# Alignment and FP4 feed-forward on eight cores: order of the second tile's steps, and codes masked in their copy

## What was changed

At the switch from recurrence to path, and in every chunk of eight rows that holds masked groups, the mask goes into the ACTIVATE that copies the codes out of PSUM. The very last group is masked on VectorE, and the other two of the last full chunk stay with `after`. Two edge transfers whose results nobody reads are left out, and ScalarE's share of the weights in the last chunk of the recurrence comes behind the masks. In tile 0, the constants of piece 2 are made before the transposes of piece 1 are copied out. In turn 1, VectorE makes the mask of tile 3 (`m`) first, and `g2` stands between `X4` and `X5`; ScalarE copies out x of tile 2 and applies the last SiLU before it makes the constants of tile 3.

```diff
+        dve.wait_ge(codes_done, 2)
+        group = CB - 2
+        cells = codes.cells(S + LAG * group, LAG)
+        nc.vector.tensor_scalar(cells, cells, late["keep"][:, group:group + 1], late["up"][:, group:group + 1],
+                                ALU.mult, ALU.add).then_inc(codes_ready, 1)
...
-                if s < ROWS:
+                if s < ROWS - LAG:
                     pe.wait_ge(row_done, s + 1)
...
+        def copy_codes(chunk):
+            act.wait_ge(codes_summed, chunk + 1)
+            if not late_groups(chunk):
+                nc.scalar.activation(codes.cells(chunk * CH, CH), sums[:, :, :], ACT.Copy).then_inc(codes_copied, 1)
+            for group in late_groups(chunk):
+                at = S + LAG * group - chunk * CH
+                copied = nc.scalar.activation(codes.cells(chunk * CH + at, LAG), sums[:, at:at + LAG, :], ACT.Identity,
+                                              scale=late["keep"][:, group:group + 1],
+                                              bias=late["up"][:, group:group + 1])
+                if group == late_groups(chunk)[-1]:
+                    copied.then_inc(codes_copied, 1)
...
-                fill.scalar(act, chunk, pair)
+                if chunk < CHUNKS_ - 1:
+                    fill.scalar(act, chunk, pair)
...
-                    act.wait_ge(codes_summed, chunk - 1)
-                    nc.scalar.activation(codes.cells((chunk - 2) * CH, CH), sums[:, :, :],
-                                         ACT.Copy).then_inc(codes_copied, 1)
-                if pair == 3 and 1 < chunk:
-                    for group in late_groups(chunk - 2):
-                        after(group)
-        for chunk in (CHUNKS_ - 2, CHUNKS_ - 1):
-            for group in late_groups(chunk):
-                after(group)
+                    copy_codes(chunk - 2)
+        for group in late_groups(CHUNKS_ - 2):
+            after(group)
+        for pair in range(CH // 2):
+            fill.scalar(act, CHUNKS_ - 1, pair)
...
-        dve.wait_ge(codes_ready, CB - 1)
+        dve.wait_ge(codes_copied, SUMMED)
+        dve.wait_ge(codes_ready, len(late_groups(CHUNKS_ - 2)) + 1)
...
+ORDERS[1] = "m h0 h1 h2 h3 h4 g0 h5 h6 g1 h7 E Z X0 X1 X2 X3 X4 g2 X5 X6 X7".split()
...
         for i, (k, w) in enumerate(PIECES):
             at = slice(k * P, (k + w) * P)
-            act.wait_ge(piece_steps[i], 5)
-            size(nc, cut(qx, at)).then_inc(x_sized, 1)
+            if i < 2:
+                size_piece(i)
             act.wait_ge(piece_steps[i], STEPS)
             nc.scalar.activation(qx["parts"][:, 0, at], qx["a"][:, at], ACT.Copy
                                  ).then_inc(of_piece(i, first_hi, xhi)[0], 1)
+            if i == 1:
+                size_piece(2)
             piece_evac(i)
...
-            if inside(n, 2):
+            if inside(n, 2) and n > 1:
                 size_x(n + 2)
             if inside(n, 1):
                 xt_evac(n + 1, t + 1)
...
             silu(n, t, 2)
+            if n == 1:
+                size_x(3)
```

More of the change, by code:

```diff
@@ L529, in late_groups, with recurrence @@
     return [g for g in range(CB - 1) if (S + LAG * g + LAG - 1) // CH == chunk]
-def recurrence(nc, es, block, table, rings, edge, al, codes, gr, late, codes_ready, turns_kept, path_room, c, fill, stored):
+def recurrence(nc, es, block, table, rings, edge, al, codes, gr, late, codes_ready, codes_copied, turns_kept, path_room, c, fill, stored):
     def sem(name):
@@ L543, in recurrence @@
         sem(n) for n in ("min_done", "row_done", "shifted", "placed", "above_done", "codes_done", "turns_summed"))
-    codes_summed, codes_copied = sem("codes_summed"), sem("codes_copied")
+    codes_summed = sem("codes_summed")
     d_loaded = rings.loaded
@@ L667, in after @@
         def after(group):
[L669 to L673, removed]
+            act.wait_ge(codes_done, 1)
             cells = codes.cells(S + LAG * group, LAG)
@@ L842, with path @@
 EARLY_CHUNK, SHARE_CHUNK = 70, 77
-def path(nc, es, block, edge, al, codes, gr, codes_ready, turns_kept, room, c, out_counts, fill, early, x, ctx_in):
+def path(nc, es, block, edge, al, codes, gr, codes_ready, codes_copied, turns_kept, room, c, out_counts, fill, early, x, ctx_in):
     def sem(name):
@@ L1521, in silu, with size_piece @@
                                  scale=1.0 / (XS * WS)).then_inc(silu_ready, 1)
+        def size_piece(i):
+            at = slice(PIECES[i][0] * P, sum(PIECES[i]) * P)
+            act.wait_ge(piece_steps[i], 5)
+            size(nc, cut(qx, at)).then_inc(x_sized, 1)
         for i, (k, w) in enumerate(PIECES):
             at = slice(k * P, (k + w) * P)
-            act.wait_ge(piece_steps[i], 5)
-            size(nc, cut(qx, at)).then_inc(x_sized, 1)
+            if i < 2:
+                size_piece(i)
             act.wait_ge(piece_steps[i], STEPS)
@@ L1931, in build @@
             gr = inner.enter_context(nc.sbuf_tensor("gr", [PD, SLOTS + 1, 1 + CW], F16))
-            codes_ready, turns_kept = (inner.enter_context(nc.semaphore(n)) for n in ("codes_ready", "turns_kept"))
+            codes_ready, codes_copied, turns_kept = (
+                inner.enter_context(nc.semaphore(n)) for n in ("codes_ready", "codes_copied", "turns_kept"))
             path_room = PathRoom(nc, inner)
-            recurrence(nc, inner, block, table, rings, edge, al, codes, gr, late, codes_ready, turns_kept, path_room, c, fill, stored)
-            path(nc, inner, block, edge, al, codes, gr, codes_ready, turns_kept, path_room, c, counts, fill, early, x, ctx_in)
+            recurrence(nc, inner, block, table, rings, edge, al, codes, gr, late, codes_ready, codes_copied, turns_kept, path_room, c, fill, stored)
+            path(nc, inner, block, edge, al, codes, gr, codes_ready, codes_copied, turns_kept, path_room, c, counts, fill, early, x, ctx_in)
         banks = [es.enter_context(nc.psum_tensor(f"banks{n}", [P, 2, KT, P], F16)) for n in range(2)]
```

## The computation

```python
x = x + align(ctx_1024, layernorm(x))           # per batch entry, 512 rows of 512
    # D = sqrt(|a|^2 + |b|^2 - 2 a b^T); R[i,j] = D[i,j] + min(R[i-1,j], R[i,j-1], R[i-1,j-1])
    # walk back from (511, 511) to (0, 0); expanded[j] += ctx[i] over the cells of the path
x = x + ffn(layernorm(x))
    # q(v): blocks of 16, scale = max|v| / 6, values rounded to 0 0.5 1 1.5 2 3 4 6
    # gate = q(h) q(w_gate)^T; up = q(h) q(w_up)^T; out = q(silu(gate) * up) q(w_down)^T
```

## Baseline

| | before |
|---|---|
| time, median of 3 runs | 786.47 us (786.34 to 786.54) |
| the profiled execution's own time | 785.85 us |
| its span, slowest core (core 1) | 784.1 us |
| spans of all cores | 781.9 to 784.1 us |
| VectorE busy | 701.3 us, 89% |
| TensorE busy | 560.5 us, 71% |
| ScalarE busy | 374.4 us, 48% |
| GpSimd busy | 93.2 us, 12% |

### One profiled run, no edit

The page is one execution under the profiler, slowest core; times in us unless marked ns, Lnnn a source line. Parts: engine busy times, 40 slices in busy tenths (PEclk is TensorE's granted clock), DMA queues, the critical chain, the costliest instruction groups (busy, mean ns, idle before and its releaser), DMA issues. The chain is left out here.

```text
span 784.1 us, 13101 instructions; the slowest of 8 cores (781.9 to 784.1 us)
## 1 busy us (share of the span) xinstructions
PE 560.5 (71%) x3083; PEld 314.5 (40%) x3083; DVE 701.3 (89%) x4119; ACT 374.4 (48%) x1196; POOL 93.2 (12%) x112
## 2 busy tenths in 40 slices
PE   3964677777777777754445555565696599999998
PEld 2423444444444444432223333332343255555555
DVE  5788999999999999989999999999679789898493
ACT  3563555555555556765555554554133233433343
POOL 3330000000000000000000000000054444312111
PEclk9995555555555555555555555555699699999999
DMA  7122121212121112220000000000100000000000
GB/s 255 40 87 48 24 38 25 38 23 38 23 38 24 38 25 37 44 88 10 14 15 10 15 25 15 18 8 0 68 28 9 5 20 9 28 15 15 14 13 28
DMA packets 55610, 25.73 MB, mean 33 GB/s; under 512 B 44660, under 2 KB 45428, under 8 KB 55536
## 3 DMA queue, kind: packets, MB, share of 16 engines
q1 hardware_dynamic: 55536, 24.90, 12.6%
HBM read 19.66 MB, written 5.23 MB: 32 GB/s over the span
## 5 line engine op out<-in xcount | busy, mean ns | idle before, releaser
L653 PE MATMUL edge<-f_R,shift_back 64*64 64x2 f32 x636 | 117.8, 253 | 83.5 <-DVE f_R L602 82.2
L653 PEld LDWEIGHTS edge<-f_R,shift_back 64*64 64x64 f32 x636 | 90.5, 201 | 150.1 <-DVE f_R L602 150.1
L691 ACT ACTIVATE f_u<-edge,big_edge 64x2 f32<-64x2 f32 x318 | 82.9, 261 | 129.0 <-PE edge L653 127.2
L899 DVE TENSOR_TENSOR_SCAN b_N<-codes,b_N 64x33 f16<-64x33 f16 x636 | 136.2, 214 | 3.6 <-ACT codes L957 0.9
L930 PE MATMUL edge<-b_N,shift_on 64*64 64x2 f16 x316 | 66.4, 210 | 98.0 <-DVE b_N L899 93.9
L957 ACT ACTIVATE codes<-edge,last_edge 64x2 f16<-64x2 f32 x316 | 84.1, 266 | 98.7 <-PE edge L930 94.4
L1787 PE MATMUL m_gu<-wgu,m_xT 128*128 128x512 f16 (+1 forms) x576 | 122.7, 371 | 10.6 <-ACT m_xT L1504 10.1
L602 DVE TENSOR_TENSOR_SCAN f_R<-f_u,f_Dr 64x17 f32<-64x17 f32 x636 | 112.2, 176 | 1.5 <-issue 0.2
L594 DVE TENSOR_TENSOR f_u<-f_R 64x16 f32<-64x16 f32 x636 | 103.0, 162 | 1.4 <-PEq L167 0.8
L930 PEld LDWEIGHTS edge<-b_N,shift_on 64*64 64x64 f16 x316 | 39.3, 124 | 139.7 <-DVE b_N L899 139.2
L1787 PEld LDWEIGHTS m_gu<-wgu,m_xT 128*128 128x128 f16 x576 | 56.6, 100 | 69.7 <-ACT m_xT L1504 10.5
(11 more groups left out here) (189 smaller groups left out, 1038.1 us busy)
## 6 DMA issues: line engine op xcount, KB each, us to landing
p_raw<-in_L_ffn_w_gate_dram SPq DMA_DIRECT2D x11, 256.0 KB, 2.9
p_raw<-in_L_ffn_w_up_dram SPq DMA_DIRECT2D x11, 256.0 KB, 2.8
f_Dr<-table SPq DMA_DIRECT2D x160, 16.0 KB, 1.8
d_xin<-in_x_dram SPq DMA_DIRECT2D x4, 512.0 KB, 7.8
table<-d_s SPq DMA_DIRECT2D x8, 256.0 KB, 2.0
p_raw<-in_L_ffn_w_down_dram SPq DMA_DIRECT2D x8, 256.0 KB, 2.6
m_craw<-in_ctx_dram SPq DMA_DIRECT2D x2, 1024.0 KB, 6.2
m_xin<-in_x_dram SPq DMA_DIRECT2D x8, 256.0 KB, 2.8
```

The lines of the kernel that those rows point to most:

```text
L653: nc.tensor.matmul(edge[:, (s // 2) % 2, 0:2], c["shift_back"][:, :], R[:, r - 1:r + 1, CW], start=True, stop=True).then_inc(shifted, 1)
L691: nc.scalar.activation(u[:, at:at + 2, 0], edge[:, (s // 2) % 2, 0:2], ACT.Identity, bias=c["big_edge"][0:PD, 0:1]).then_inc(placed, 1)
L899: nc.vector.tensor_tensor_scan(N[:, rho, 0:1 + 2 * CW], codes.halves(SLOTS - 1 - done), N[:, (rho + 1) % BODY, 0:1 + 2 * CW], 1.0, ALU.is_ ...
```

## Measured

Run time went down by 0.88%.

| | before | after |
|---|---|---|
| time, median of 20 runs | 785.86 us | 778.54 us |
| ratio after to before | | 0.9912 (95% interval 0.9899 to 0.9926) |
| spans of the cores of die 1 in the profiled execution | 782.2 to 784.0 us | 774.5 to 776.9 us |

The kernel became 7.3 us faster by the medians.

The account below looks back on a forecast made before the run. The prediction took the end to be held up in three places by one engine waiting for ScalarE. Its terms, 1.0 + 0.9 + 3.3 + 0.8 = 6.0 us off 786.47, gave 780.5 us, range 778.5 to 783.0 (8 chances in 10).

Parts of the forecast that it names:

- The switch: From recurrence to path: first scan about 1.6 us earlier, part given back to queued edges; counted as 1.0 us.
- The first tile: VectorE's 1.72 us wait for the third piece's constants: VectorE gains about 1.3 us, about 0.9 us comes through.
- The copy of x ahead of the constants: Before the third tile: ScalarE copies at about 607, VectorE's later waits go, TensorE starts the fourth tile 3.3 us earlier.
- The early mask: Ahead of align(3): removes TensorE's 4.15 us wait, moves GpSimd's boxes off VectorE's long steps on h; 0.8 us.
- Behind that TensorE is busy without a gap, so the gain is kept: After the wait ahead of align(3), TensorE has no further wait, so the time gained reaches the end.
- The other side: Strongest objection: fourth tile's constants await a late SiLU, VectorE stalls, edges queue; end near 788 us; slower: 0.03.

## Looking back

### Why the prediction came out, and where its steps missed

The main cause, as the runs show it: the change takes away what held VectorE up in its own sequence: waits for results of ScalarE, and steps that GpSimd slowed. VectorE is the fuller engine there (from the sum x + alignment of the fourth tile to that of the fifth it was busy 22.7 of 28.1 us before, TensorE 17.9). Between fixed points of its program the kernel became 2.0 us shorter at the switch to the path, 1.8 us from the first tile's sum to the third's, 0.9 us from there to the fourth's and 2.8 us from there to the fifth's; behind that the two kernels take the same time (148.36 and 148.37 us). Together that is 7.4 us, and the measured times differ by 7.3 (785.86 to 778.54 us); about 0.6 of the 1.8 us is the clock that the cores happened to have in the two traces. The forecast was 6.0 us, 780.5 in a range from 778.5 to 783.0. The time lies only just inside: the forecast counted from 786.47 us, the median of three runs, 0.6 above that of twenty, and the term of the switch was 1.0 too small.

- **The switch was put at 1.0 us: mis-sized, it is 2.0.** The forecast let the path start 1.6 us earlier and gave 0.6 back to edges queued behind weight copies. It started 2.02 us earlier. The queued edges cost one wait of 0.35 us, of which almost nothing is left at the first tile. With recurrence and path put back as they were, and nothing else, the kernel took 780.6 us, 2.1 more than with the change.
- **The first tile was put at 0.9 us: about right, though the two traces differ by 1.8.** With the third piece's constants made late again that stretch grew by 1.2 us, and the kernel took 779.56 us, 1.0 more. The other 0.6 us is TensorE's granted clock, not the change: with late constants the stretch takes 24.7 us on cores where the clock is 0.50 from 4 to 12 us after the first tile's sum and 24.0 to 24.3 on the others, in the kernel before and in that run alike; five of eight cores before were of the first kind, and none of the four that were read after. The forecast's wait of 1.72 us was that of the core with the shortest one; five cores waited 2.37 us.
- **The copy of x ahead of the constants, put at 3.3 us, gave 2.8: the mechanism held, and the size is not one number.** TensorE began the third tile 8 us earlier, and, as forecast, only VectorE's waits counted. Holding ScalarE's copy up so that TensorE came 2.6 us later left the time as it was (778.35 us). With the old order TensorE had no wait from that start on until 765.38 us, so its start did hold up the rest; with the new one VectorE takes over as soon as its own waits are gone. In every kernel with the old order the stretch from the fourth tile's sum to the fifth's is 25.46 us plus the wait that VectorE has ahead of its first chunk of the third tile's h, for the SiLU, against 25.04 with the new one. That wait is 1.04 to 2.62 us on the cores of the kernel before, so the term is 1.5 to 3.0 us by core. The forecast read 2.59 us on one core, near the longest. It also did not count that GpSimd's arithmetic for a later path mask would now fall on the last step of quantising h in the next turn, which takes 2.09 us there where it had taken 1.61.
- **The early mask, put at 0.8 us, gave 0.9, by one of its two reasons.** The forecast had it take away TensorE's wait of 4.15 us; TensorE now waits 3.10 us a little later instead. With the mask alone put back, the stretch grew by 0.87 us, though TensorE's 4 us wait came back as well: that wait cost nothing. What did was GpSimd's arithmetic for the next path mask, which then runs beside VectorE's last three steps of quantising h (6.73 us together, against 4.86 with the early mask, which gives 1.0 of it back in other steps). The Trainium skill, "SBUF — State Buffer", section "Who interferes with whom", says that a VectorE instruction with two SBUF inputs contends with a GpSimd instruction that reads SBUF, and a reduction does not. The trace agrees: those three steps have two inputs, and the reduction that opens the same quantisation takes 1.61 us in both orders, with GpSimd at work beside it.
- **"Behind that TensorE is busy without a gap, so the gain is kept": it held from the fourth tile on, and not ahead of it.** Once it has begun that tile, TensorE of the changed kernel waits nowhere until 757.90 us (on the core whose lines are shown). In the third tile's turn, ahead of that, it now waits 1.97 us for VectorE's mask and 2.26 us for a copy that ScalarE makes once VectorE is done with h, and that is where more than half of its 8 us went.
- **The other side did not come about.** The SiLU of the second tile's last chunk, which could have stalled VectorE, was done at 603.68, and VectorE needed it at 609.69.

Undone singly, the order of x and the mask cost 1.9 and 0.9 us up to the fifth tile's sum, 2.8 together; the two traces differ there by 3.7. The same wait accounts for that: it was 1.13 to 1.59 us on the four cores with the order alone undone, and 2.1 to 2.6 on six of the eight cores before. With both undone the cores took from 1.4 to 3.1 us more from the fourth tile's sum to the fifth's, after the same TensorE wait of 10.03 us. How long TensorE then runs at the lower of its two clocks (1.2 instead of 2.4 GHz) differs from core to core, and VectorE's wait follows it (1.02 us on one core, 2.67 on another). What stays open is what decides on which core it is long, and how much each edit at the switch gives by itself.

### What to carry to other kernels

When one engine waits long, look at who waits for it next. TensorE's wait of 10 us ahead of the third tile was its longest in the feed-forward part, yet only the 2.8 us that came back as waits of VectorE, the fuller engine, were worth anything. Read such a wait on every core before pricing it: here it was 1.0 us on one and 2.6 on another. An in-order engine that copies results and also makes constants should copy what is ready first; and a helper that slows some steps of the full engine should run beside those that it leaves alone.

### What the runs showed of the hardware

With the second turn put back as it was before, and after the same wait of 10.03 us, TensorE's first 48 products took 11.81 us on one core and 13.46 us on another: the granted clock came back from 0.50 to 1.00 after about 3 us on the one and about 6 on the other. A long wait of TensorE thus has a price that is not fixed, and the slowest core sets the kernel's time. In the changed kernel, with waits of 2.30 to 3.86 us there, the time from the fourth tile's sum to the fifth's, which held this wait, is 25.04 us on all four cores that were read.
